# Recommendation tower on one core: 8 steps of 256 samples, eleven one-hot tables, gathers that pause for the gram products

### What is the reference?

```python
# 2048 samples, 26 features, 128 numbers each; tables of 1000, 1250, 12500 or 125000 rows
e = stack([tbl_f[ids[:, f]] for f in range(26)], axis=1)       # (2048, 26, 128)
sd = einsum('bfd,bd->bf', e, dense)                            # 26 dots with the dense row
ss = einsum('bfd,bgd->bfg', e, e)                              # pairs i < j of the 26
h = concatenate([dense, sd, pairs(ss), dense], axis=1)         # 128 + 26 + 325 + 128
h = maximum(h @ W_top1 + b_top1, 0)                            # 607 -> 512
h = maximum(h @ W_top2 + b_top2, 0)                            # 512 -> 256
y = h @ W_top3                                                 # 256 -> 1
```

### What was edited?

The kernel works in 8 steps of 256 samples. Three more tables (two of 1000 rows, one of 1250) become one-hot lookups, so that 15 features are gathered, 30 gathers a step in 8 groups with a buffer each. Groups 0 to 3 of the next step may be gathered as soon as their buffers are free; group 4 waits until the current step's last gram product is made. Lookups have 256 columns. `gram` takes two samples in a matmul: 64 stationary columns (two samples padded to 32 vectors) by 52 moving ones, of which the two blocks of a sample with itself are kept, by four copies of ScalarE for 8 pairs of samples. The pairs leave the turned tile in nine copies of column blocks and not in 26, with the rows of `W_top1` placed to match. The tower of a step runs in the next step, and the last one behind the last gram.

```diff
-ONEHOT = [4, 6, 7, 9, 10, 15, 17, 19]
+ONEHOT = [4, 6, 7, 9, 10, 15, 17, 19, 22, 0, 5]
+def pair_blocks():
+    blocks, at = [], 0
+    for c0, n in [(0, 2)] + [(c, 3) for c in range(2, VECS - 1, 3)]:
+        width = max(c0 + n, 3)
+        blocks.append((c0, n, width, at))
+        at += n * width
...
-    PER = 4
+    PER = 2
...
-    RING = 2 * PER
-    AHEAD = 8
+    RING = 5
+    AHEAD = 4
...
-    ROWS_RING = 6
+    EARLY = 4
...
+    ROWS_AT_FIRST = {2: 0, 4: 1, 7: 2, 9: 3, 11: 4, 13: 5, 16: 6, 19: 7}
+    ROWS_AFTER = {4: 0, 5: 1, 6: 2, 7: 3, 9: 4, 11: 5, 13: 6, 15: 7}
+    TURN_AFTER = {RING - 1: 0, RING: 1}
+    PAIRS_AFTER = {5: 0, 8: 1}
+    LAYER1_AFTER = {9: 0, 10: 1, 12: 2, 13: 3}
+    LAYER2_AFTER = {15: 0, 16: 1}
+    LAYER3_AFTER = 18
...
-        rows = sb("rows", [P, ROWS_RING, FG, TD, DIM])
-        vecT = sb("vecT", [P, QS, VECS])
+        rows = sb("rows", [P, GROUPS, FG, TD, DIM])
+        vecT = sb("vecT", [P, DS, BL])
...
-            for g in range(DUOS * GROUPS):
-                d, j = g // GROUPS, g % GROUPS
-                if g >= ROWS_RING:
-                    freed = g - ROWS_RING
-                    pool.wait_ge(vec_filled, rows_at(freed // (2 * GROUPS), freed % (2 * GROUPS)) + 1)
...
+            for d in range(STEPS):
+                for j in range(GROUPS):
+                    if d:
+                        pool.wait_ge(vec_filled, rows_at(d - 1, j) + 1)
+                    if d and j == EARLY:
+                        pool.wait_ge(vec_filled, gram_at(d - 1, TD - 1, QUARTERS - 1) + 1)
...
-                for c in range(GC):
-                    last = nc.vector.tensor_copy(pairs[:, tile % 2, pairs_of(c, c + 1)], turned[:, c, 0:c + 1])
+                for c0, n, width, m0 in pair_blocks():
+                    last = nc.vector.tensor_copy(
+                        pairs[:, t, m0:m0 + n * width].rearrange("p (c i) -> p c i", i=width),
+                        turned[:, c0:c0 + n, 0:width])
...
-                nc.scalar.copy(dots[:, tile % 2, h * HALF:(h + 1) * HALF, :],
-                               vec_bank[use % 2][:, 0:HALF * GC].rearrange("p (i f) -> p i f", f=GC)
-                               ).then_inc(vec_drained, 1)
+                got = vec_bank[use % 2][:, 0:PART * 2 * GC].rearrange("p (i b f) -> p i b f", b=2, f=GC)
+                for j in range(4):
+                    last = nc.scalar.copy(dots[BL * j:BL * (j + 1), t, k * PART:(k + 1) * PART, :],
+                                          got[BL * j:BL * (j + 1), :, j % 2, :])
+                last.then_inc(vec_drained, 1)
...
-                for i in range(HALF):
-                    for j in range(4):
-                        s = t * P + BL * j + h * HALF + i
-                        last = nc.tensor.matmul(vec_bank[into % 2][BL * j:BL * j + GC, i * GC:(i + 1) * GC],
-                                                vecT[:, s, 0:GC], vecT[:, s, 1:VECS], start=True, stop=True)
+                for i in range(PART):
+                    for g in range(2):
+                        s0 = t * P + 2 * BL * g + 2 * (k * PART + i)
+                        last = nc.tensor.matmul(
+                            vec_bank[into % 2][2 * BL * g:2 * BL * (g + 1), 2 * GC * i:2 * GC * (i + 1)],
+                            vecT[:, s0:s0 + 2, :].rearrange("d s v -> d (s v)"), vecT[:, s0:s0 + 2, 1:VECS],
+                            start=True, stop=True)
...
+            for d in range(STEPS):
+                if d == 1:
+                    pe.wait_ge(w1x_summed, 1)
+                for p in range(PACKS):
+                    if d == 0 or p >= AHEAD:
+                        table_step(d, p)
+                    rows_after = ROWS_AFTER if d else ROWS_AT_FIRST
+                    if p in rows_after:
+                        transpose_rows(d, rows_after[p])
+                    if d:
+                        mlp(d - 1, p)
...
+                for t in range(TD):
+                    for k in range(QUARTERS):
+                        gram(d, t, k)
+                        if d + 1 < STEPS and k % 2:
+                            table_step(d + 1, 2 * t + k // 2)
+            for p in range(PACKS):
+                mlp(STEPS - 1, p)
```

More of the change, by code:

```diff
@@ L9 @@
 HID1, HID2 = 512, 256
-ONEHOT = [4, 6, 7, 9, 10, 15, 17, 19]
+ONEHOT = [4, 6, 7, 9, 10, 15, 17, 19, 22, 0, 5]
 VECS = FEATS + 1
 PAIRS = VECS * (VECS - 1) // 2
-KT = 3
-KP = PAIRS // KT
+KT, KP = 3, 126
 TILES = 16
 P = 128
+def pair_blocks():
[4 more added lines that the diff above has]
+        at += n * width
+    assert at == KT * KP
+    return blocks
 def build(nc, dense_t, ids, ids_t, tables, weights, y):
-    fp32, fp32r, fp16, i32 = (mybir.dt.float32, mybir.dt.float32r, mybir.dt.float16, mybir.dt.int32)
+    fp32, fp32r, i32 = mybir.dt.float32, mybir.dt.float32r, mybir.dt.int32
     ALU, ACT = mybir.AluOpType, mybir.ActivationFunctionType
-    TD, TQ = 2, 4
-    DUOS, QUADS = TILES // TD, TILES // TQ
-    DS, QS = TD * P, TQ * P
+    TD = 2
+    STEPS = TILES // TD
+    DS = TD * P
     RP = 125
@@ L31, in build @@
     CH_MAX = max(CH)
-    assert all(tables[f].shape[0] == RP * c for f, c in zip(ONEHOT, CH)) and NG % 2 == 0
-    PER = 4
+    assert all(tables[f].shape[0] == RP * c and c % 2 == 0 for f, c in zip(ONEHOT, CH))
+    PER = 2
     PACKS = PER * NH
     PW = CH_MAX // PER
-    assert all(c == CH_MAX for c in CH)
-    RING = 2 * PER
-    AHEAD = 8
+    RING = 5
+    AHEAD = 4
     RAWS, HIGHS = 3, 2
@@ L55, in build, with rows_at, gram_at, group @@
     NW = W3 + 1
[L57 to L78, removed]
+    ROWS_AT_FIRST = {2: 0, 4: 1, 7: 2, 9: 3, 11: 4, 13: 5, 16: 6, 19: 7}
[5 more added lines that the diff above has]
+    LAYER3_AFTER = 18
+    VEC_USES = GROUPS + QUARTERS * TD
+    def rows_at(d, j):
+        return VEC_USES * d + j
+    def gram_at(d, t, k):
+        return VEC_USES * d + GROUPS + QUARTERS * t + k
     def place(v):
         return VECS - 1 - v
-    def pairs_of(c, n):
-        end = PAD + PAIRS - c * (c + 1) // 2
-        return slice(end - 1, end - 1 - n if end > n else None, -1)
+    def group(j):
+        return GATHERED[FG * j:FG * (j + 1)]
     ids_v = ids.rearrange("(p t) f -> p t f", t=TILES)
@@ L100, in build @@
         ids_all = sb("ids_all", [P, TILES, FEATS], i32)
-        rows = sb("rows", [P, ROWS_RING, FG, TD, DIM])
-        xT = sb("xT", [P, 2, QS])
-        vecT = sb("vecT", [P, QS, VECS])
+        rows = sb("rows", [P, GROUPS, FG, TD, DIM])
+        xT = sb("xT", [P, 2, DS])
+        vecT = sb("vecT", [P, DS, BL])
         parts = sb("parts", [RP, PARTS, sum(CH), DIM], fp32r)
[L105 to L112, removed]
+        onehot = sb("onehot", [RP, RING, PW, DS], fp32r)
+        idsT = sb("idsT", [P, DS], fp32r)
+        ids_i = xT[:, 1, :].bitcast(i32)
+        lines = sb("lines", [97, 2 * DS])
+        y_quad = [lines[32 * q:32 * q + 1, :] for q in range(STEPS // 2)]
+        pick = sb("pick", [P, P], fp32r)
         ident = sb("ident", [P, P])
-        late_len = max(2 * (PAD + PAIRS) + KT * DS + 3 * BL * GC + (M1 + M2) * DS, (RAWS + HIGHS) * CH_MAX * DIM)
+        heights = sorted(set(CH))
+        row_i = {c: sb(f"row_i{c}", [RP, c], i32) for c in heights}
+        row_f = {c: sb(f"row_f{c}", [RP, c]) for c in heights}
+        late_len = max(2 * KT * KP + KT * DS + 3 * BL * GC + (M1 + M2) * DS, (RAWS + HIGHS) * CH_MAX * DIM)
         late = sb("late", [P, late_len])
@@ L153, in build @@
         weights_loaded, w1x2_loaded = sem("weights_loaded"), sem("w1x2_loaded")
-        gathered = [sem(f"gathered{n}") for n in range(ROWS_RING)]
-        ones_set, ident_set, pick_set = sem("ones_set"), sem("ident_set"), sem("pick_set")
+        gathered = [sem(f"gathered{n}") for n in range(GROUPS)]
+        ident_zero, ident_set, pick_set = sem("ident_zero"), sem("ident_set"), sem("pick_set")
         rows_numbered, row_f_set = sem("rows_numbered"), sem("row_f_set")
-        ids_cast = sem("ids_cast")
+        ids_cast, pad_set = sem("ids_cast"), sem("pad_set")
         masked, high_set, low_set = sem("masked"), sem("high_set"), sem("low_set")
@@ L198, in _ @@
             sp.dma_start(w1x2, weights[:, 0:HID1]).then_inc(w1x2_loaded, 16)
[L199 to L205, removed]
+            for d in range(2, STEPS):
+                load_x(d)
@@ L207, in _ @@
+            for q in range(STEPS // 2):
+                sp.wait_ge(work_drained, NW * 2 * (q + 1))
+                sp.dma_start(y.rearrange("(p q t) o -> q p (t o)", p=P, q=STEPS // 2)[q:q + 1],
+                             y_quad[q].rearrange("o (p t) -> o p t", p=P)).then_inc(y_stored, 16)
+            sp.wait_ge(y_stored, 16 * (STEPS // 2))
         @block.gpsimd
         def _(pool):
-            nc.gpsimd.memset(ident[:], 0.0).then_inc(ones_set, 1)
-            nc.gpsimd.memset(pick[:], 0.0).then_inc(ones_set, 1)
@@ L211, in _ @@
-            nc.gpsimd.iota(row_i[:], pattern=[[1, CH_MAX]], base=0, channel_multiplier=CH_MAX
-                           ).then_inc(rows_numbered, 1)
```

(145 more changed lines are left out.)

218 lines of the change are left out of this document (56 added, 162 removed).

### What did one profiled run look like?

The page is one execution under the profiler, slowest core; times in us unless marked ns, Lnnn a source line. Parts: engine busy times, 40 slices in busy tenths (PEclk is TensorE's granted clock), DMA queues, the critical chain, the costliest instruction groups (busy, mean ns, idle before and its releaser), DMA issues.

```text
span 576.5 us, 12166 instructions
## 1 busy us (share of the span) xinstructions
PE 378.3 (66%) x5392; PEld 281.7 (49%) x5392; DVE 226.9 (39%) x579; ACT 178.5 (31%) x221; POOL 279.2 (48%) x297
## 2 busy tenths in 40 slices
PE   2771759146469489736487598936556868458886
PEld 0450537135257357515366466724445645347664
DVE  6911758105286243304458134302519335005220
ACT  1500533302144243321215234421215134144332
POOL 7776667632407566752504576663322756620000
PEclk9966578657699699957778988976769969859999
DMA  8532523110101111210101111210100111100000
GB/s 202 130 86 51 161 62 87 42 33 22 38 4 51 41 41 51 67 44 20 35 9 28 46 51 44 62 46 25 29 26 18 50 41 45 51 19 4 6 0 1
DMA packets 11739, 26.93 MB, mean 47 GB/s; under 512 B 5176, under 2 KB 5304, under 8 KB 11552
## 3 DMA queue, kind: packets, MB, share of 16 engines
q0 software_dynamic: 9216, 18.89, 12.4%
q1 hardware_dynamic: 2472, 7.27, 4.6%
HBM read 26.14 MB, written 0.01 MB: 45 GB/s over the span
## 4 chain that ended last, share of the span: by engine, by line
PE 49%; another core or an unknown queue 22%; issue 14%; ACT 13%; DVE 1%; DMA 1%; SPq 0%; DVEq 0%; ACTq 0%
PE sum_bank L447 17%; PE vec_bank L473 11%; PE work_bank L499 7%; ACT vecT L323 7%; PE work_bank L509 5%; PE vec_bank L463 4%; ACT vecT L317 3%; PE work_bank L495 2%; ACT late L349 1%; PE id_bank L433 1%; PE work_bank L487 1%; DMA late<-in_tbl 1%; DVE onehot L260 1%; PE work_bank L517 1%
## 5 line engine op out<-in xcount | busy, mean ns | idle before, releaser
L228 POOL DMA_INDIRECT rows<-in_tbl,ids_all x288 | 276.5, 960 | 229.5 <-PE vec_bank L463 115.3
L260 DVE TENSOR_TENSOR onehot<-id_bank,row_f 125x1024 fp32r<-125x1024 f32 x128 | 149.7, 1216 | 137.8 <-remote 90.0
L447 PE MATMUL sum_bank<-onehot,parts 125*128 125x512 f32 x512 | 170.3, 469 | 17.4 <-issue 8.7
L447 PEld LDWEIGHTS sum_bank<-onehot,parts 125*128 125x128 f32 x512 | 104.9, 219 | 47.9 <-issue 21.9
L323 ACT COPY vecT<-vec_bank 128x512 f32<-128x512 f32 x72 | 84.1, 1205 | 106.4 <-remote 74.6
L473 PE MATMUL vec_bank<-vecT 128*26 128x26 f32 x4096 | 64.5, 204 | 77.0 <-issue 62.5
L473 PEld LDWEIGHTS vec_bank<-vecT 128*26 128x26 f32 x4096 | 53.2, 118 | 97.2 <-issue 79.0
L271 DVE STREAM_TRANSPOSE late<-late 128x832 f32<-128x832 f32 x16 | 28.8, 1802 | 178.7 <-ACT late L332 178.7
L463 PE MATMUL vec_bank<-ident,rows 128*128 128x128 f32 x288 | 49.3, 301 | 54.2 <-ACT vecT L323 40.6
L463 PEld LDWEIGHTS vec_bank<-ident,rows 128*128 128x128 f32 x288 | 38.9, 155 | 69.2 <-issue 51.7
L332 ACT COPY late<-vec_bank 128x416 f32<-128x416 f32 x32 | 16.3, 508 | 126.0 <-PE vec_bank L473 125.9
(11 more groups left out here) (23 smaller groups left out, 71.3 us busy)
## 6 DMA issues: line engine op xcount, KB each, us to landing
rows<-in_tbl,ids_all POOLq DMA_INDIRECT x288
late<-in_tbl SPq DMA_DIRECT2D x8, 480.0 KB
w_all<-in_weights SPq DMA_DIRECT2D x1, 1540.0 KB
xT<-in_dense_t SPq DMA_DIRECT2D x4, 256.0 KB
late<-in_weights SPq DMA_DIRECT2D x1, 256.0 KB
ids_all<-in_ids SPq DMA_DIRECT2D x1, 208.0 KB, 2.9
late<-in_tbl SPq DMA_DIRECT2D x8, 20.0 KB
vecT<-in_ids_t SPq DMA_DIRECT2D x1, 64.0 KB
```

Of the source, the lines that this page charges most:

```text
L228: nc.gpsimd.indirect_dma_start(rows[:, g % ROWS_RING, n, t, :], None, tables[f], bass.IndirectOffsetOnAxis(ids_all[:, TD * d + t, f:f + 1], 0)
L260: nc.vector.tensor_tensor(onehot[:, use % RING, :, :], bass.AP(got.tensor, got.offset, [got.ap[0], [0, PW], [1, QS]]), bass.AP(numbers.ten ...
L447: last = nc.tensor.matmul(sum_bank[into % 2][:], parts[:, part, CH_AT[n] + c0 + c, :], onehot[:, use % RING, c, :], start=(p % PER == 0 an ...
```

### How long did it take before?

| | |
|---|---|
| median of 3 runs | 577.6 us |
| profiled execution | 578.35 us, span 576.5 us |
| mean granted TensorE clock | 0.818 of full speed |
| TensorE busy | 378.3 us (66%), 5392 matmuls |
| GpSimd busy | 279.2 us (48%), 288 gathers |
| VectorE busy | 226.9 us (39%) |
| ScalarE busy | 178.5 us (31%) |
| chain that ended last | TensorE 49%, another core or an unknown queue 22%, issue 14%, ScalarE 13% |

### What was expected?

The prediction took TensorE's waits, in gram beside gathers and elsewhere for GpSimd's nearly continuous gathers, to lie on the path. Seven steps of 59 us (413), a first of 80 and a last tower of 15 gave 508; predicted 505 us, range 455 to 560.

### Did it help?

Slower: a run takes 10.5% more time than it did.

The changed kernel takes 651.7 us (median of 10 runs, 633.1 to 660.9); the kernel before, run beside it, 577.0 (573.9 to 580.0). The ratio is 1.105, interval 1.099 to 1.111. It leaves out runs more than 1.5% above the fastest of their kernel; by the medians it is 1.13. The profiled execution took 650.4 us.

The account below looks back on a forecast made before the run.

Parts of the forecast that it names:

- Both waits end: Gram stage and rest: TensorE's waits lie on the path; gathers cut to 30 a step, 37 us, and kept out of gram.
- The work of a step: One step of 256 samples: gram 13 us, lookups 25, transposes, tower and ids 17, stall 4; 59 us against 68.
- The slow rival: Lookups on TensorE: weight load doesn't hide, 0.24 us each, 13 us more a step, about 600 us; slower had chance 0.08.
- the whole bracket of 0.15 to 0.24: Lookups: time in us of a float32r matmul of 256 columns, depending on whether loading the weights hides; 0.17 taken.
- First step and tail: Start and end of the kernel: first step, with eleven tables to split, ends at about 80 us; last tower adds 15.

### Why was the prediction wrong?

**The main cause.** The kernel is slower because the stop, which holds a step's gathers from the fifth of eight groups on until the last gram product before them, lines up the gathers in one run of 22 behind each gram, and such a run brings all engines almost to a stand. With the stop alone taken out the kernel takes 576.7 us, against 651.7 with it: 75 us, the whole of the loss against the 577.0 of the kernel before. (By the ratios to that kernel, 1.105 with the stop and 1.001 without, it is some 60 us.) All the rest of the change nets to nothing against the kernel before. But 576.7 us still lies outside the forecast of 455 to 560: without the stop a step of 256 samples still loses 15.0 us to its gathers, for which the forecast put nothing.

**Both waits end (wrong, the step that failed).** The prediction held that TensorE's idle time in the gram stage came from gathers beside it, and that elsewhere TensorE waited for rows; gathers kept out of gram and cut from 36 to 30 per 256 samples would end both. The first half is right: the gram stage with its lookups takes 13 us at clock 1.00, as forecast, and in the kernel before, with later gathers left out, the gram products of a quad took 28 us in place of 50. Only six pauses of 0.5 to 1.3 us, 5.3 us in all, were left there that were not the gathers'. The second half is not right. When the gathers ran but nobody read their rows, the kernel took 654.7 us, no less than with readers. In the kernel before, too, the profile puts little of the idle time of TensorE's transposes down to gathers, and far more of GpSimd's to the transposes that free its buffers (us in all, times, longest, over the whole kernel):

```profile
POOL rows L228 <- PE vec_bank L463: 115.3, 12, 20.0
PE vec_bank L463 <- DMA rows<-in_tbl,ids_all: 9.3, 3, 4.1
```

Gathers hold up lookups and copies too, whoever needs the rows; moved out of a 13 us stage they met the other 65 us of the step. In the run of 22 gathers TensorE had 12 us of work in 31 us, at clock 0.68, and ScalarE's copy of rows transposed at 267.4 us started at 291.9.

**The work of a step (sized too high).** Forecast 59 us; with the gathers after the first step left out, a step takes 51.3 us, and the kernel 466.2. The lookup was taken as 0.17 us; 16 of 256 columns take 2.08 us, 0.13 each, which for the 148 behind the gram is 6 of the 8 us. Had the gathers cost nothing, the kernel would have been well below the 505 us forecast. Half as many gram matmuls are recorded, 2048 for 4096, not a quarter as the prediction said. The forecast held its step against 68 us of the kernel before, 22 of which were lost to gathers: without the later gathers that kernel takes 45.4 us for the same samples, and 436.6 in all. So the change adds 30 us of work, which the forecast didn't set against the gain.

**The slow rival (wrong).** It had the weight load not hiding, lookups at 0.24 us and 600 us in all. At 0.13 us the lookups are cheaper than the whole bracket of 0.15 to 0.24; the kernel passed 600 us for another reason.

**First step and tail.** Forecast: the first gram ends at 80 us and 15 us follow the last. In the trace they are 97 and 23 us, together 25 us of the 147 between forecast and result. The tail is 23 us with the later gathers left out as well, so it was mis-sized; the first gram then ended at 84 us, though the first step had its own gathers beside it.

**Length of the run against other reasons.** With each group of four gathers held until TensorE had finished some more lookup packs, the kernel took 547.2 us, 5% less than the kernel before, with the same matmuls and the same gathers; between lookups and beside 20 gathers in groups of four TensorE was busy 33 of 33 us. Cutting the lookups of the kernel before to 256 columns cost only 11 us. Plain DMAs that SyncE issued, of the same bytes into the same buffers, 14 or 16 in a row, cost next to nothing: 467.9 us against 466.2 without any.

**What stays open.** Which part of the chip a run of gathers blocks wasn't settled, nor whether it is GpSimd's issuing or the scattered rows that does it. The idle time looked like instructions that come late, but the DMA records of the changed kernel, for 276 to 288 us and then 288 to 292, show gather packets only:

```profile
q0 software_dynamic: 320, 0.66, 20.7%
```

```profile
q0 software_dynamic: 32, 0.07, 6.4%
```

No instruction block moved from 269 to 300 us, while the engines stood and when they went on; the last one before moved between 262 and 269. The Trainium skill ("Runtime: NRT & Kernel Launch", section Instruction fetch mechanics) says that engines refill instructions in blocks of 16 KiB; the page of the profile agrees in size (34 packets of one instruction queue, 0.56 MB). By that rule a block should have been seen moving had the engines stood for want of one. A late release from TensorE fits ScalarE, VectorE and GpSimd going on within 0.3 us of each other, but was only argued, and it doesn't say why TensorE itself slows down.

### What carries over to other kernels?

Gathers that GpSimd issues are not free for the other engines: before you move them away from a sensitive stage, look at what they do to the stage where they land, and measure with unread gathers whether a wait is for data or from interference. Give them in short groups with a pause tied to TensorE's progress, rather than behind one stop that releases them all at once, and away from stages like gram, where even four in a row were felt. Leaving all gathers out once, and putting plain loads in their place once, gives the work and the price apart.

### What did the runs show of the hardware that was not expected?

A gather is issued every 1.25 us. In the six runs of 22 that stand behind a gram, the other engines begin to stall 8 to 10 us after the run's start; TensorE then gets out single instructions about 0.7 us apart, and in the run from 260.7 us ScalarE and VectorE stood for 15.0 and 22.8 us, until 4 us after its last gather. Between lookups, groups of four with pauses of 1.3 to 3.2 us showed no such stall; eight in a row, up to the start of a gram, did (2.89 us of TensorE, 4.08 of ScalarE). Beside gram products four were enough: TensorE paused for 0.93 us, up to 4.3 us after the first of them was issued, where the changed kernel's gram stage, without gathers, was busy 12.9 of 13.0 us.

The Trainium skill ("SBUF — State Buffer", section Who interferes with whom) holds that DMA never contends with a compute engine. Plain loads of the same bytes, issued by SyncE, agree with that, 467.9 us against 466.2 without. GpSimd's gathers did hold up compute engines: with nobody reading their rows, they added 188.5 us (654.7 less 466.2). The section speaks of SBUF's ports, and no run here shows whether the gathers do it there.
